# Finishing a tile's rows in parts over several steps, in a two-layer graph attention kernel

**Profile.** The page is one execution under the profiler, slowest core; times in us unless marked ns, Lnnn a source line. Parts: engine busy times, 40 slices in busy tenths (PEclk is TensorE's granted clock), DMA queues, the critical chain, the costliest instruction groups (busy, mean ns, idle before and its releaser), DMA issues.

```text
span 1752.4 us, 23469 instructions
## 1 busy us (share of the span) xinstructions
PE 1609.2 (92%) x8104; PEld 1322.0 (75%) x8104; DVE 1267.1 (72%) x1558; ACT 677.0 (39%) x1175; POOL 935.8 (53%) x935
## 2 busy tenths in 40 slices
PE   7799999999999999997789999999999999998996
PEld 6787888887888888886677777777777777777774
DVE  4668777777777777766357777778777778777775
ACT  4344344344443433443233433333333433333332
POOL 2456555555555565554445555555555555555554
PEclk9999999999999999999899999999999999999998
DMA  5367777777777777788325766776766776776774
GB/s 174 95 165 187 182 182 197 185 178 182 182 194 183 198 185 180 182 215 217 94 84 144 186 167 171 185 191 163 183 163 175 185 187 163 181 184 158 184 189 109
DMA packets 167750, 302.59 MB, mean 173 GB/s; under 512 B 39760, under 2 KB 68432, under 8 KB 167504
## 3 DMA queue, kind: packets, MB, share of 16 engines
q1 hardware_dynamic: 106192, 133.28, 31.7%
q0 software_dynamic: 36864, 134.23, 26.8%
q10 hardware_dynamic: 24576, 33.59, 8.3%
HBM read 157.29 MB, written 9.44 MB: 95 GB/s over the span
## 4 chain that ended last, share of the span: by engine, by line
PE 45%; DVE 35%; POOL 5%; ACTq 5%; ACT 5%; issue 4%; DMA 1%; SPq 0%; POOLq 0%
PE banks L395 15%; DVE ring L614 10%; DVE neg_max L586 8%; PE banks L294 7%; PE banks L397 7%; PE banks L296 7%; PE banks L295 7%; DVE ring L619 6%; POOL a_lo L700 5%; ACTq L194 5%; ACT a_hi L507 2%; DVE rows L627 1%; DVE rows L629 1%; DVE rows L631 1%; DVE q_t L550 1%
## 5 line engine op out<-in xcount | busy, mean ns | idle before, releaser
L700 POOL TENSOR_TENSOR a_lo<-turned,a_hi 128x512 fp32r<-128x512 f32 x512 | 737.7, 1455 | 637.2 <-ACT a_hi L507 637.0
L395 PE MATMUL banks<-wh,a_hi 128*128 128x512 f32 x2048 | 764.9, 411 | 108.6 <-POOL a_lo L700 103.4
L488 ACT ACTIVATE ring<-banks,neg_max 128x1024 f32<-128x1024 f32 x256 | 286.1, 1117 | 866.1 <-DVE neg_max L586 866.1
L395 PEld LDWEIGHTS banks<-wh,a_hi 128*128 128x128 f32 x2048 | 389.7, 190 | 262.7 <-POOL a_lo L700 157.4
L397 PE MATMUL banks<-wh,a_lo 128*128 128x256 f32 x2048 | 579.7, 283 | 0.0
L586 DVE TENSOR_REDUCE neg_max<-banks 128x1 f32<-128x1024 f32 x256 | 309.8, 1210 | 273.9 <-PE banks L296 273.8
L614 DVE SCALAR_TENSOR_TENSOR ring<-ring,weight,load 128x1024 f32<-128x1024 f32 x256 | 412.9, 1613 | 12.3 <-DMA load<-adj 9.6
L294 PE MATMUL banks<-x_t,q_t 128*128 128x512 f32 x1024 | 405.0, 396 | 5.6 <-DVE x_t L550 4.0
L296 PE MATMUL banks<-x_t,q_t 128*128 128x512 f32 x1024 | 401.4, 392 | 0.0
L295 PE MATMUL banks<-x_t,q_t 128*128 128x512 f32 x1024 | 401.3, 392 | 0.0
L397 PEld LDWEIGHTS banks<-wh,a_lo 128*128 128x128 f32 x2048 | 392.1, 191 | 4.6
(11 more groups left out here) (66 smaller groups left out, 727.4 us busy)
## 6 DMA issues: line engine op xcount, KB each, us to landing
load<-adj POOLq DMA_DIRECT2D x256, 512.0 KB, 5.2
turned<-ring SPq DMA_DIRECT2D x1536, 64.0 KB, 4.1
turned<-ring ACTq DMA_DIRECT2D x512, 64.0 KB, 4.0
ring<-x SPq DMA_DIRECT2D x8, 512.0 KB, 5.4
rows<-x SPq DMA_DIRECT2D x32, 128.0 KB, 3.4
x_scratch<-rows SPq DMA_DIRECT2D x32, 128.0 KB, 3.6
ring<-x_scratch SPq DMA_DIRECT2D x8, 512.0 KB, 5.2
rows<-x_scratch SPq DMA_DIRECT2D x32, 128.0 KB, 4.4
```

The source lines that it names most:

```text
L395: nc.tensor.matmul(psum[:, bank, :], a_hi[:, s, b], wh[:, k].rearrange("p a d -> p (a d)"), start=start, stop=stop, skip_group_check=True)
L488: nc.scalar.activation(ring[:, i % RING, :].rearrange("p (b e) -> p b e", b=2), psum[:, 2 * (i % 2):2 * (i % 2) + 2, :], ACT.Exp, bias=neg ...
L700: nc.gpsimd.tensor_tensor(a_lo[:, j % 2].rearrange("p b (r j) -> p b r j", r=QUADS), as_f32(turned[:, unit % 2, :, b:b + SUB, :]).rearrang ...
```

**Timings so far.**

| what | before |
|---|---|
| time, median of 3 | 1756.03 us (1752.26 to 1757.13) |
| profiled execution, its own time | 1754.34 us |
| span of the profile | 1752.4 us |
| TensorE matmul busy | 1609.2 us (92%) |
| VectorE busy | 1267.1 us (72%) |
| GpSimd busy | 935.8 us (53%) |
| ScalarE busy | 677.0 us (39%) |
| granted TensorE clock, mean | 0.986 |
| chain that ended last | PE 45%, DVE 35%, POOL 5%, ACTq 5%, ACT 5%, issue 4% |

**Reference program.**

```python
def _gat_layer(x, W, adj):                      # N = 4096, D = 256
    proj = x @ W
    Wh, Ws = jnp.split(proj, 2, axis=-1)
    scores = Wh @ Ws.T
    a = jax.nn.softmax(scores, axis=-1) * adj
    out = a @ Wh
    out = out + x
    return jax.nn.leaky_relu(out, NEG_SLOPE)    # 0.01

def reference(x, adj, L0_gnn_W_stack):
    h = x
    for l in range(2):
        h = _gat_layer(h, W_stack[l], adj)
    return _layernorm(x + h, axis=-1)           # eps 1e-5
```

**Patch.** The finish (two additions from PSUM and the activation) moves from step 11 to step 13 after the tile's first chunk. In layer 2 the statistics come one step later, inverse deviation and normalisation one more, and the store a step after that. GpSimd's inverse deviation stands at the end of its step, behind the two subtractions and the load of adj. VectorE's part of q moves to the next step, behind that step's weighing and turning and ahead of its maximum; the first q of a layer stays. The last tile of a layer keeps its finish at step 11, with its statistics in the same step.

```diff
--- before.py
+++ after.py
@@ -37,9 +37,10 @@
     WPAIRS = TILES // 2
     LAG_WEIGH = 4
     LAG_PRODUCT = 7
-    LAG_ROWS = 11
+    LAG_ROWS = 13
     OFFSET = CHUNKS + 4
-    STEPS = OFFSET + CHUNKS + LAG_ROWS + 3
+    LAG_LAST_ROWS = CPT + LAG_PRODUCT
+    STEPS = OFFSET + CHUNKS + LAG_LAST_ROWS + 3
     LATE_GROUP = OFFSET + 3
 
 
@@ -142,6 +143,21 @@
                     return layer * TILES + n // CPT
             return None
 
+
+
+        finish_at, stats_at, normalise_at, store_at = {}, {}, {}, {}
+        for tile in range(LAYERS * TILES):
+            of_layer, of = divmod(tile, TILES)
+            lag, apart = (LAG_ROWS, 1) if of < TILES - 1 else (LAG_LAST_ROWS, 0)
+            at = of_layer * OFFSET + CPT * of + lag
+            finish_at[at] = tile
+            if of_layer < LAYERS - 1:
+                store_at[at + apart] = tile
+            else:
+                stats_at[at + apart] = tile
+                normalise_at[at + apart + 1] = tile
+                store_at[at + apart + 2] = tile
+
         def x_groups_at(step):
             n = step - CHUNKS
             if 0 <= n < 4:
@@ -166,6 +182,11 @@
                     made.append(("q", layer * PAIRS + n // 8 + 1))
             return made
 
+
+        def comes_later(side):
+            kind, n = side
+            return kind == "q" and n % PAIRS > 0
+
         side_order = [("q", 0)] + [s for step in range(STEPS) for s in sides_before(step) + sides_after(step)]
         side_place = {s: n for n, s in enumerate(side_order)}
 
@@ -252,18 +273,13 @@
 
                     sp.wait_ge(side_done, side_place["q", PAIRS - 1] + 1)
                     sp.dma_start(as_f32(w_part[:]).rearrange("p a k e -> p (a k e)"), w_next_dram).then_inc(w_next_loaded, 16)
-                done = tile_at(step - LAG_ROWS - 1)
-                late = LATE_GROUP == step
-                if late:
-                    store_rows(TILES - 1)
+                stored = store_at.get(step)
+                if stored is not None:
+                    store_rows(stored)
+                if step == LATE_GROUP:
                     for p in range(2):
                         sp.wait_ge(rows_stored[p], 16 * (TILES // 2))
                     load_x(2 * GROUPS - 1)
-                if done is not None and done != TILES - 1 and done < TILES:
-                    store_rows(done)
-                last = tile_at(step - LAG_ROWS - 2)
-                if last is not None and last >= TILES:
-                    store_rows(last)
                 for g in x_groups_at(step):
 
                     if g < GROUPS + 2:
@@ -280,10 +296,9 @@
                 i = chunk_at(step - LAG_WEIGH)
                 if i is not None:
                     move_blocks(i)
-                if done is not None and done < TILES:
-                    refill_rows(done)
-                if last is not None and last >= TILES:
-                    refill_rows(last)
+                stored = store_at.get(step - 1)
+                if stored is not None:
+                    refill_rows(stored)
             for p in range(2):
                 sp.wait_ge(rows_stored[p], 16 * TILES)
 
@@ -631,8 +646,13 @@
                 activated = nc.vector.scalar_tensor_tensor(y, y, SLOPE, y, ALU.mult, ALU.max)
                 if layer < LAYERS - 1:
                     activated.then_inc(rows_done, 1)
-                    return
-                activated.then_inc(row_step, 1)
+                else:
+                    activated.then_inc(row_step, 1)
+
+            def row_stats(t):
+                p = t % 2
+                y = rows[:, p, :]
+                done = ROW_STEPS[0] * TILES + ROW_STEPS[1] * (t - TILES)
                 dve.wait_ge(row_step, done + 2)
                 dve.wait_ge(first_loaded[p], 16 * ((t - TILES) // 2 + 1))
                 nc.vector.tensor_tensor(y, y, first_rows[:, p, :], ALU.add).then_inc(row_step, 1)
@@ -660,7 +680,8 @@
                 split_x(g)
             split_side(("q", 0))
             for step in range(STEPS):
-                ready, done, last = tile_at(step - CPT), tile_at(step - LAG_ROWS), tile_at(step - LAG_ROWS - 1)
+                ready, done, of_stats, whole = (tile_at(step - CPT), finish_at.get(step), stats_at.get(step),
+                                                normalise_at.get(step))
                 late = step == LATE_GROUP
                 if ready is not None:
                     row_weights(ready)
@@ -670,6 +691,9 @@
                 if i is not None:
                     weigh(i)
                     turn_blocks(i)
+                for side in sides_after(step - 1):
+                    if comes_later(side):
+                        split_side(side)
                 for side in sides_before(step):
                     split_side(side)
                 if late:
@@ -680,11 +704,14 @@
                 if i is not None:
                     chunk_max(i)
                 for side in sides_after(step):
-                    split_side(side)
-                if last is not None and last >= TILES:
-                    normalise_rows(last)
+                    if not comes_later(side):
+                        split_side(side)
+                if whole is not None:
+                    normalise_rows(whole)
                 if done is not None and not late:
                     finish_rows(done)
+                if of_stats is not None:
+                    row_stats(of_stats)
 
         @block.gpsimd
         def _(pool):
@@ -732,9 +759,6 @@
                 for kind, v in sides_before(step) + sides_after(step):
                     if kind == "wh":
                         pick_columns(v)
-                done = tile_at(step - LAG_ROWS - 1)
-                if done is not None and done >= TILES:
-                    invert_std(done)
                 k = chunk_at(step - LAG_PRODUCT)
                 if k is not None:
                     split_a(2 * k)
@@ -744,6 +768,9 @@
 
                     pool.wait_ge(a_done, m + 1)
                     load_adj(nc.gpsimd, m + 2)
+                whole = normalise_at.get(step)
+                if whole is not None:
+                    invert_std(whole)
 
 
 # ---- launch: one core; inputs and output as the reference has them ----
```

**Predicted.** The kernel was taken as bound by a ring of engines in program order, TensorE busiest, each step needing VectorE, ScalarE, then GpSimd. Layer 2's 50 us and layer 1's 16 us gave 66 us saved: 1690 us, range 1660 to 1722.

**After the run.** Change in run time: -3.5%.

The kernel takes 1692.72 us (1689.17 to 1694.56), against 1754.91 us for the kernel before: a ratio of 0.9649, interval 0.9637 to 0.9661. It was forecast faster, at 1690 us.

What follows compares the result with a forecast made beforehand.

Steps and rivals of the forecast that it cites:

- Layer 2 at layer 1's rate: In layer 2, without VectorE's bursts, pairs of tiles take 3.6 us less, 58 us over 16 pairs, taken as 50.
- the 8 us taken off for the statistics: In layer 2, statistics remain extra work, so the 58 us over 16 pairs were taken as 50.
- Layer 1: a mis-sized term: Layer 1 loses the q wait and the finish beside the weights: 1 us a pair of 48.3, 16 us.
- GpSimd's wait for the variance: In layer 2 GpSimd stands 3.3 us a tile for the deviation, ahead of subtractions TensorE waits for; the change moves it behind.
- The slower case: Weighing meets GpSimd's subtractions more often: 1 us in each of 256 steps, half reaching TensorE; about 1800 us, chance 0.03.

**Why the prediction was right, and which of its terms were not.**

**The main cause.** In layer 2 VectorE came late to its maximum in three steps of every pair of tiles, and each late maximum delayed all that hangs on it: ScalarE's exponentials and the upper parts of the weighed chunk, GpSimd's lower parts, and so TensorE's product. One of these steps was that of q, the projected rows that the scores are made from: VectorE stood 3.66 us for it ahead of a weighing and a turning that need no q. Moving only VectorE's part of q a step later took the kernel from 1755.4 to 1724.5 us (ratio 0.9818). The other two were those of the rows: a burst of 2.7 us on VectorE, the finish (two additions and the activation) and the statistics, between the last maximum of a tile and the next tile's weights. Moving and cutting them on top of the q move, with GpSimd's order as it was, gave 1695.2 us (0.9639). Each is worth about 30 us, and together they are the whole of the measured 1692.7 us (0.9649). TensorE's pair of tiles in layer 2 went from 52.3 to 48.1 us, with the matmuls of 14 pairs the same, 3305 and 3306. The steps agree with this: from one maximum to the next, the step with q went from 9.02 to 7.00 us, and the two with the rows from 8.2 to 7.0 us each.

**Layer 2 at layer 1's rate: the mechanism was right, the size too small.** It was said that the excess of layer 2 over layer 1 comes from VectorE's bursts and would go. Layer 1's pairs take about 48 us in both kernels, and layer 2 came down to 48.1. The term was put at 50 us; the trace shows 65 us, 58 in the 14 pairs and 7 at layer 2's two ends. About half of the 15 us that were missing lay in the reading: the excess was taken as 3.6 us a pair from stretches that do not hold whole pairs, and counted pair by pair it is 52.3 less 48.2, 4.1 us. The other half was the 8 us taken off for the statistics, and nothing had to be taken off: spread over steps with room, they cost TensorE nothing.

**Layer 1: a mis-sized term.** 16 us were forecast, from the wait for q and from the finish beside the weights. Measured: 0 up to 889 us, with 4280 matmuls in both kernels. The regular pairs became 0.3 us shorter (48.2 to 47.8 us), not 1 us, and at 889 us nothing of that was left; what took it back was not looked into. The wait for q did go (19.8 us over 10 in 300 to 800 us), but it was 2 us there and not 3.66, and the step that held it was 7.31 us against 6.99 after. The finish had been lying in a gap in which VectorE waits for ScalarE's factors anyway, which now shows as 26.6 us of waiting over 21 tiles. TensorE was busy 194.47 of 200 us there before and 195.80 after. The two errors, 16 us too much and 15 too little, cancelled: that the time came out within 3 us of the forecast is luck.

**GpSimd's wait for the variance: the step that failed.** It was counted as a cost, 3.3 us a tile, that putting the inverse deviation behind the subtractions would take away. With that order alone changed, the kernel was slower, 1786.4 us (ratio 1.0166); with it and the q move 1746.7 us, where the q move alone had 1724.5. And with the order put back in the changed kernel it took 1695.2 us, the same within the intervals, though GpSimd then waited 2 us a tile. The wait had kept GpSimd's subtractions off VectorE's burst. Once they ran beside it, a VectorE addition of 0.16 us took 1.14, but the weighing behind took 1.29 instead of 2.22, and the step with the burst and the next one together were no longer than before (12.5 and 12.7 us). The larger loss was TensorE's clock. With the order alone changed, TensorE's waits for the lower parts ran together into fewer and longer ones (92 with the longest 1.9 us became 54 with the longest 3.0, 90.4 and 95.3 us in all), and behind one of them in each pair the granted clock fell to 0.50. The step in which this happened took 8.18 us; the same step of the next tile, without the fall, took 6.65. That is about 1.5 of the 2.3 us by which the pair was longer. The new order does no harm once the burst is gone, and it is no part of the gain.

The Trainium skill, "SBUF — State Buffer", section "Who interferes with whom", says that a VectorE instruction with two inputs in SBUF contends with a GpSimd instruction that reads SBUF, and that the later one waits until the earlier is done. By that rule, the trace agrees for the additions (0.42 us became 1.53, 0.16 became 1.14, each ending close to the end of a subtraction).

**Why the parts are not independent.** With the rows and GpSimd's order changed but q left in its place the kernel was slower than before, 1765.6 us (1.005): the statistics then fall in the step in which VectorE stands for q. TensorE stood 3.85 us there, and its granted clock fell to 0.50, the lower level, for some microseconds. What part of this is the clock is only an estimate from the mean grant of 0.95, up to 43 of the 73 us that separate this kernel from the changed one; it was not tried apart.

**The slower case** that was named, more of the weighing falling on the subtractions, did not come. In layer 2 weighings of over 1.8 us fell from 47 to 23 of 128, and all weighings of both layers together from 412.9 to 372.3 us. (By the terms given for it this case would have been 1818 us, 128 more than the forecast, and not about 1800.) Nor were the variants that lost time slower by the weighing: small operations beside it were held up by GpSimd's subtractions, and more was lost by the clock.

**Left open.** Cutting the rows in two without moving them was not tried, so how much the cut is worth at the old place isn't known. Nor were the rows changed without both of the other parts, so what GpSimd's order adds to the loss with q in its old place stays open.

**What to carry to other kernels.**

When engines in program order wait for one another in a ring, look for operations that make an engine stand (here q, 3.66 us) with independent work right behind them, and for pieces of work that fall in the step where another wait already is; move them apart, one to each step with room. A long wait in the list need not be a cost: one of 3.3 us a tile, removed alone, made the kernel 30 us slower, and in the final schedule its place made no difference. Look not only at how long TensorE waits in all but also at its longest single waits and at the granted clock behind them, since much the same waiting in fewer pieces cost more. Test the parts alone and in pairs: one part of this change loses time by itself, and two of them together lose time without the third.

**What the runs showed of the hardware.**

- VectorE operations on one to four elements a partition were held for up to 1 us by GpSimd's subtraction (0.16 to 1.14 us, 0.23 to 0.78 us), so the cost of such an overlap isn't in proportion to the size of the operation.
- In layer 2 of the kernel before, where TensorE's longest wait was 1.9 us, the granted clock stayed at 1.00. With the rows changed and q left in its place, a wait of 3.85 us was followed by a granted clock of 0.50 in a stretch of 4 us, in which two matmuls of the product took 0.64 us together, against 0.35 us at the full clock (1226.12 to 1226.47 us in the kernel before). With only GpSimd's order changed, a wait of 2.59 us was followed by 0.50, and one of 2.33 us a tile later was not. A late step costs more than its delay once that happens.
